# TensorE's weight offsets of the expert stage: loaded a ring at a time instead of one per tile

## The chip, the cores and the metric

The kernel runs on one core of one Trainium2 chip. The metric is the device time of one execution in microseconds (us). Of the kernel before, three runs took 441.75, 442.22 and 440.1 us; the median is 441.75 us.

## The reference

One transformer-like block over 16 batches of 512 tokens of 128 values. Cut to what matters here:

```python
mod = (_silu(L0_c) @ L0_wmod).reshape(16, 6, 1, -1)        # sa, ca, ga, sb, cb, gb
h = _layernorm(x) * (1 + ca) + sa
x = x + ga * attention(h)                 # Q = K = V = h @ Wq + bq, softmax over 512 keys
h = _layernorm(x) * (1 + cb) + sb
route = sigmoid(h @ Wr + br)              # 8 experts, each token goes to the best one
for e in range(8):
    y = gelu(h @ W1[e], approximate=False) @ W2[e]         # 128 -> 512 -> 128
    out = out + mask_e * y
x = x + gb * out * max_prob
```

The reference computes every expert for every token and masks. The kernel computes only the chosen expert: it sorts the tokens by expert first, so the expert that a block of tokens needs is known only when the kernel runs.

## The kernel before, in words

The first part (up to about 250 us in the profile) is the attention with the router. It scatters each token's row to a DRAM table in which each expert has a region of its own. VectorE then counts the tokens of each expert and makes a plan of 71 tiles of 128 rows (`TILES`). The plan is two small integer rows in SBUF, with one word per tile and one word ahead of them for "tile -1": `tile_row` is the row of the table where the tile starts, and `tile_weights` is the column where its expert's weights start in `w1_hi`, `w1_lo` and `w2_sb`. The last operation of the plan raises the semaphore `plan_ready` (line 1074).

The second part, the expert stage, is the place of the change. SyncE's queue loads the rows of the tiles into a ring of 12 buffers (`RING`, `load`, lines 388 to 395; the first 12 before that at line 398). For a tile TensorE does four things: `flip_rows` transposes the rows (line 593); ScalarE and VectorE split the result in a high and a low part (`f_hi` line 788, `f_lo` line 1082); `up` multiplies with W1 in three matmuls of 512 columns (lines 604 to 606); ScalarE applies the gelu (line 796); `flip_gelu` transposes it in four pieces (line 617); VectorE copies it (`probs_t`, line 1091); `down` multiplies with W2, four fp32 matmuls that appear as eight in the trace (line 630). VectorE gates the result and adds the residual (lines 1099 to 1105) and GpSimd scatters it to the output (line 1206).

These steps are laid out in slots, one slot per tile, written by hand: in the slot of tile k, TensorE flips the rows of tile k+2, does `up` of k+1, `flip_gelu` of k and `down` of k-1. The order of the lines is the order on the engine. `ffn_slots` (lines 289 to 297) writes slots -2 to 11 out, then makes a hardware loop of four iterations (`Fori(1, 5)`) with 12 slots each, and writes slots 60 to 71 out. Every engine runs the same frame with its own slot.

The matmuls of `up` and `down` take their weights from a column that depends on the tile's expert. The column is in a register of TensorE's sequencer, the part of the engine that reads the program, does register work and waits, and hands matmuls to the array. `load_weight` (lines 572 to 577) loads one word of `tile_weights` into a register; it stands between `up` and `flip_gelu` in every slot. `load_weights_of` (lines 579 to 584) loads several neighbouring words with one load instruction. It is used where registers can't be carried over: 2 words ahead of the first slot, and 3 words (tiles k-1, k, k+1) at the start of each loop iteration and behind the loop. In both, each loaded value is followed by a register operation and an assertion that check its bounds.

A second wait of one instruction, and the address arithmetic of a matmul with a register in its address, are instructions of the sequencer as well. Line 261 is the helper through which such waits pass.

Of the kernel before, what the change touches and what calls it, by code (L numbers as in the profile page):

```python
# [24 lines left out]
def adaln_block(nc, x_in, Wq, bq, Wr, br, W1, W2, c_in, wmod, out):  # L25
    B, S, H = x_in.shape
    E, _, F = W1.shape
    J = S // P
    KF = F // P
# [6 lines left out]
    TILES = N // P + E - 1  # L36
    RING = 12
# [7 lines left out]
    with ExitStack() as ctx:  # L45
        def sb(name, shape, dt=F32):
            return ctx.enter_context(nc.sbuf_tensor(name, shape, dt))
# [109 lines left out]
        tile_weights = sb("tile_weights", [1, TILES + 1], I32)  # L157
# [129 lines left out]
        FFN_FROM, FFN_TO = 1, (TILES - 2) // RING  # L287
# [11 lines left out]
        def real_tile(t):  # L299
            return not isinstance(t, int) or 0 <= t < TILES  # L300
# [6 lines left out]
        def fill_tails(eng, engine_type, experts):  # L307

            eng.wait_ge(tails_ready, 1)
            _, firsts = nc.values_load_multi_w_load_instructions(  # L310
                tail_row[0:1, experts[0]:experts[-1] + 1], engines=[engine_type],
                min_val=0, max_val=(E - 1) * REGION + N)
            for first in firsts:
                eng.dma_start(rows_dram[bass.ds(first, P), :], pad_rows[:]).then_inc(tails_filled, 16)
# [3 lines left out]
        def _(sp):  # L318
# [43 lines left out]
            def slot(i, k):  # L362
# [16 lines left out]

            sp.wait_ge(plan_ready, 1)  # L380
            _, first_rows = nc.values_load_multi_w_load_instructions(  # L381
                tile_row[0:1, 1:1 + RING], engines=[mybir.EngineType.SP], min_val=0, max_val=E * REGION)

# [26 lines left out]
        def _(pe):  # L410
# [156 lines left out]
            nc.tensor.matmul(side[1][:, 0:E], ones[:], seen[:], start=True, stop=True).then_inc(counts_ready, 1)  # L567


            weights = {}  # L570

            def load_weight(i, k):
                t = RING * i + k
                if not real_tile(t):
                    return
                at = slice(t + 1, t + 2) if isinstance(t, int) else bass.ds(t + 1, 1)
                weights[k] = pe.value_load(tile_weights[0:1, at], min_val=0, max_val=(E - 1) * F)

            def load_weights_of(i, first, count):
                t = RING * i + first  # L580
                _, regs = nc.values_load_multi_w_load_instructions(
                    tile_weights[0:1, bass.ds(t + 1, count)], engines=[mybir.EngineType.PE],
                    min_val=0, max_val=(E - 1) * F)
                weights.update(zip(range(first, first + count), regs))

            def flip_rows(i, k):
                t = RING * i + k
                if not real_tile(t):
                    return
                pe.wait_ge(rows_loaded[k % RING], 16 * (i + k // RING + 1))  # L590

                wait(pe, f_split, t - 1)
                nc.tensor.transpose(side[k % 2][:, 0:P], rows[:, k % RING, 0:H], ident[:]).then_inc(f_flipped, 1)  # L593

            def up(i, k, weights):
                t = RING * i + k
                if not real_tile(t):
                    return
                w = weights[k]
                pe.wait_ge(f_split, t + 1)  # L600

                wait(pe, gelu_done, t - 1)
                o = scores[k % 2][:]
                nc.tensor.matmul(o, f_lo[:, k % 2, :], w1_hi[:, bass.ds(w, F)], start=True, stop=False)  # L604
                nc.tensor.matmul(o, f_hi[:, k % 2, :], w1_lo[:, bass.ds(w, F)], start=False, stop=False)  # L605
                nc.tensor.matmul(o, f_hi[:, k % 2, :], w1_hi[:, bass.ds(w, F)], start=False, stop=True  # L606
                                 ).then_inc(up_done, 1)

            def flip_gelu(i, k):
                t = RING * i + k  # L610
                if not real_tile(t):
                    return
                pe.wait_ge(gelu_done, t + 1)

                wait(pe, gelu_t_ready, t - 1)
                for f in range(KF):
                    last = nc.tensor.transpose(flipped[k % 2][:, f * P:(f + 1) * P],  # L617
                                               probs[:, k % 2, f * P:(f + 1) * P], ident[:])
                last.then_inc(gelu_flipped, 1)

            def down(i, k, weights):
                t = RING * i + k
                if not real_tile(t):
                    return
                w = weights[k]
                pe.wait_ge(gelu_t_ready, t + 1)

                wait(pe, gated_ready, t - 1)
                for f in range(KF):
                    last = nc.tensor.matmul(mixed[k % 2][:, 0:H], probs_t[:, k % 2, f * P:(f + 1) * P],  # L630
                                            w2_sb[:, bass.ds(w + f * H, H)],
                                            start=(f == 0), stop=(f == KF - 1))
                last.then_inc(down_done, 1)

            def ffn_slot(i, k):
                if isinstance(i, int) and k == -2:
                    load_weights_of(0, 0, 2)
                elif isinstance(i, int) and k == RING * FFN_TO or not isinstance(i, int) and k == 0:
                    load_weights_of(i, k - 1, 3)
                flip_rows(i, k + 2)  # L640
                up(i, k + 1, weights)
                load_weight(i, k + 2)
                flip_gelu(i, k)
                down(i, k - 1, weights)

            pe.wait_ge(plan_ready, 1)
            pe.wait_ge(w1_split, E)
            pe.wait_ge(w2_loaded, 16)
            ffn_slots(pe, ffn_slot)


# [587 lines left out]
```

## Time and profile before

| | |
|---|---|
| median of 3 runs | 441.75 us (440.1 to 442.22) |
| the profiled execution | 441.75 us |
| its span, first to last instruction | 440.0 us |
| TensorE busy | 373.5 us (85%) |
| VectorE, ScalarE, GpSimd busy | 307.5, 234.1, 212.4 us |
| mean granted TensorE clock | 0.953 |
| expert stage, first to last matmul | about 266.5 to 431 us |

The profiled execution took 1.75 us more than its span; that rest lies outside the instructions. "PE" is TensorE's array, "PEld" its weight load, "DVE" VectorE, "ACT" ScalarE, "POOL" GpSimd, "SP" SyncE; a name with a q behind it (PEldq, SPq) is that engine's sequencer. "issue" as the reason for an idle time says that the engine waited for nothing that the profile shows.

### The profile page before, as it was taken

The numbers are of one execution on the slowest core, as the hardware profiler recorded it, in microseconds if no ns is written. First come the engines' busy times: TensorE is split into PE (matmuls) and PEld (weight loads), VectorE is DVE, ScalarE is ACT, GpSimd is POOL, SyncE is SP. The second block draws the span as 40 slices with busy tenths as digits, with TensorE's granted clock in tenths as the row PEclk, the third lists the DMA queues.
The fourth block names the chain that finished last, engine by engine and source line by source line (L and its number), as shares of the span: only waits on it lengthen the run. The fifth ranks groups of instructions, "written<-read, shape, count | busy, mean of one in ns | idle before, by whom it ended". The sixth has DMA issues, their size and how long they took to land. (4 is left out here: it accounts for less than half of the span.)

```text
span 440.0 us, 11043 instructions
## 1 busy us (share of the span) xinstructions
PE 373.5 (85%) x2606; PEld 316.1 (72%) x2607; DVE 307.5 (70%) x1253; ACT 234.1 (53%) x522; POOL 212.4 (48%) x288
## 2 busy tenths in 40 slices
PE   3799999898998989989984407999999999999991
PEld 2587787777776777767874305988979889788891
DVE  5489987887779777977776522766767667666671
ACT  2598876876778666866753112433434333333330
POOL 4045775456554565547456720444434444344442
PEclk9999999999999999999998556999999999999996
DMA  3471133222432234222274257343444434334100
GB/s 91 114 229 60 29 106 133 96 83 86 132 121 80 75 120 132 95 70 75 103 213 177 90 202 217 103 132 98 121 110 130 121 92 123 115 98 137 44 31 6
DMA packets 29992, 48.28 MB, mean 110 GB/s; under 512 B 5088, under 2 KB 19587, under 8 KB 29968
## 3 DMA queue, kind: packets, MB, share of 16 engines
q1 hardware_dynamic: 22448, 30.20, 24.5%
q0 software_dynamic: 6368, 16.92, 10.3%
q10 hardware_dynamic: 1152, 0.87, 0.6%
q8 instruction: 11, 0.18, 0.2%
q14 instruction: 13, 0.11, 0.1%
HBM read 29.26 MB, written 19.17 MB: 110 GB/s over the span
## 5 line engine op out<-in xcount | busy, mean ns | idle before, releaser
L1206 POOL DMA_INDIRECT out_dram<-y_out,tokens x71 | 69.8, 983 | 107.4 <-DVE y_out L1105 90.3
L1179 POOL DMA_INDIRECT sorted_rows<-payload,slots x64 | 65.1, 1017 | 66.3 <-DVE slots L990 32.2
L630 PE MATMUL mixed<-w_sb,probs_t 128*128 x568 | 75.2, 275 | 0.8 <-DVE probs_t L1091 0.6
L491 PE MATMUL mixed<-v_sb,probs_t 128*128 128x128 f32 x512 | 69.7, 279 | 2.1 <-ACT probs_t L713 1.4
L1091 DVE COPY probs_t<-flipped 128x512 f32<-128x512 f32 x71 | 49.1, 691 | 30.7 <-PE flipped L617 27.4
L630 PEld LDWEIGHTS mixed<-w_sb,probs_t 128*128 128x128 f32 x568 | 69.0, 192 | 1.1 <-issue 1.1
L491 PEld LDWEIGHTS mixed<-v_sb,probs_t 128*128 128x128 f32 x512 | 62.1, 191 | 4.3 <-ACT probs_t L713 3.1
L705 ACT ACTIVATE probs<-scores,neg_max 128x512 f32<-128x512 f32 x64 | 44.1, 689 | 37.3 <-DVE neg_max L885 31.2
L788 ACT ACTIVATE f_hi<-side 128x128 fp32r<-128x128 f32 x71 | 19.7, 277 | 76.8 <-PE side L593 69.0
L796 ACT ACTIVATE probs<-scores 128x512 f32<-128x512 f32 x71 | 42.4, 597 | 33.2 <-PE scores L606 30.0
L882 DVE TENSOR_REDUCE row_max<-scores 128x1 f32<-128x512 f32 x64 | 43.8, 685 | 9.4 <-PE scores L468 9.2
L713 ACT ACTIVATE probs_t<-flipped 128x512 f32<-128x512 f32 x64 | 37.9, 595 | 19.3 <-remote 18.7
L617 PEld LDWEIGHTS flipped<-ident,probs 128*128 128x128 f32 x284 | 35.2, 141 | 11.8 <-issue 3.1
L617 PE MATMUL flipped<-ident,probs 128*128 128x128 f32 x284 | 43.3, 275 | 0.2
L478 PE MATMUL flipped<-ident,probs 128*128 128x128 f32 x256 | 39.9, 278 | 3.6 <-ACT probs L705 3.1
L478 PEld LDWEIGHTS flipped<-ident,probs 128*128 128x128 f32 x256 | 30.4, 146 | 12.5 <-ACT probs L705 10.1
L593 PE MATMUL side<-ident,rows 128*128 128x128 f32 x71 | 20.3, 286 | 21.0 <-DMA rows<-sorted_rows 16.9
L466 PE MATMUL scores<-q_hi,q_lo 128*128 128x512 f32 x64 | 36.0, 562 | 0.0
L604 PE MATMUL scores<-w_hi,f_lo 128*128 x71 | 34.9, 492 | 0.1
L1082 DVE TENSOR_TENSOR f_lo<-side,f_hi 128x128 fp32r<-128x128 f32 x71 | 20.2, 285 | 17.9 <-ACT f_hi L788 17.9
L1099 DVE TENSOR_TENSOR gated<-mixed,rows 128x128 f32<-128x128 f32 x71 | 20.7, 292 | 14.6 <-PE mixed L630 11.9
L1164 POOL TENSOR_SCALAR payload<-gate,route_max 128x128 f32<-128x128 f32 x64 | 23.5, 379 | 15.2 <-DVE route_max L962 14.2
(136 smaller groups left out, 744.1 us busy)
## 6 DMA issues: line engine op xcount, KB each, us to landing
rows<-sorted_rows SPq DMA_DIRECT2D x71, 194.0 KB, 2.4
x_raw<-in_L_attn_inputs_dram SPq DMA_DIRECT2D x16, 256.0 KB, 2.6
x_res<-in_L_attn_inputs_dram SPq DMA_DIRECT2D x16, 256.0 KB
gate<-stored_gates SPq DMA_DIRECT2D x32, 64.0 KB
w_raw<-in_L_ffn_W_dram SPq DMA_DIRECT2D x1, 2048.0 KB, 9.9
out_dram<-y_out,tokens POOLq DMA_INDIRECT x71, 2.7
sorted_rows<-payload,slots POOLq DMA_INDIRECT x64
sorted_rows<-pad_rows SPq DMA_DIRECT2D x5, 194.0 KB
```

The source lines that it names most:

```text
L466: nc.tensor.matmul(o, q_lo[:, b.p, mine], q_hi[:, b.p, :], start=True, stop=False)
L478: last = nc.tensor.transpose(flipped[j % 2][:, k * P:(k + 1) * P], probs[:, j % 2, k * P:(k + 1) * P], ident[:])
L491: last = nc.tensor.matmul(mixed[j % 2][:, 0:H], probs_t[:, j % 2, k * P:(k + 1) * P], v_sb[:, b.p, k, :], start=(k == 0), stop=(k == J - 1))
L617: last = nc.tensor.transpose(flipped[k % 2][:, f * P:(f + 1) * P], probs[:, k % 2, f * P:(f + 1) * P], ident[:])
L630: last = nc.tensor.matmul(mixed[k % 2][:, 0:H], probs_t[:, k % 2, f * P:(f + 1) * P], w2_sb[:, bass.ds(w + f * H, H)], start=(f == 0), sto ...
L705: nc.scalar.activation(probs[:, j % 2, :], scores[j % 2][:], ACT.Exp, bias=neg_max[:, c:c + 1], scale=SCALE, accum_out=den[:, c:c + 1]).th ...
L713: nc.scalar.activation(probs_t[:, j % 2, :], flipped[j % 2][:], ACT.Copy).then_inc(probs_t_ready, 1)
L796: nc.scalar.activation(probs[:, k % 2, :], scores[k % 2][:], ACT.Gelu).then_inc(gelu_done, 1)
L882: nc.vector.tensor_reduce(row_max[:, c:c + 1], scores[j % 2][:], AX_X, ALU.max, negate=True).then_inc(max_found, 1)
L1091: nc.vector.tensor_copy(probs_t[:, k % 2, :], flipped[k % 2][:]).then_inc(gelu_t_ready, 1)
L1179: nc.gpsimd.indirect_dma_start(rows_dram, bass.IndirectOffsetOnAxis(ap=slots[:, c:c + 1], axis=0), payload[:, b.p, j, :], None).then_inc(s ...
L1206: nc.gpsimd.indirect_dma_start(out_rows, bass.IndirectOffsetOnAxis(ap=tokens[:, k % RING:k % RING + 1], axis=0), y_out[:, k % RING, :], No ...
```

## The change

All offsets that a stretch of slots needs are loaded with one load instruction at the head of the stretch: 16 words (tiles -1 to 14) ahead of slot -2, 14 words (tiles -1 to 12 of the iteration) at slot 0 of each of the four loop iterations, and 12 words (tiles 59 to 70) behind the loop. The load of one word in every slot is gone. The values are the same, and so is every matmul.

```diff
-            def load_weight(i, k):
-                t = RING * i + k
-                if not real_tile(t):
-                    return
-                at = slice(t + 1, t + 2) if isinstance(t, int) else bass.ds(t + 1, 1)
-                weights[k] = pe.value_load(tile_weights[0:1, at], min_val=0, max_val=(E - 1) * F)
-
             def load_weights_of(i, first, count):
                 t = RING * i + first
                 _, regs = nc.values_load_multi_w_load_instructions(
                     tile_weights[0:1, bass.ds(t + 1, count)], engines=[mybir.EngineType.PE],
                     min_val=0, max_val=(E - 1) * F)
-                weights.update(zip(range(first, first + count), regs))
+                return dict(zip(range(first, first + count), regs))
...
+            weights = {}
+
             def ffn_slot(i, k):
+                if not isinstance(i, int) and k == 0:
+                    weights.update(load_weights_of(i, -1, RING + 2))
                 if isinstance(i, int) and k == -2:
-                    load_weights_of(0, 0, 2)
-                elif isinstance(i, int) and k == RING * FFN_TO or not isinstance(i, int) and k == 0:
-                    load_weights_of(i, k - 1, 3)
+                    weights.update(load_weights_of(0, -1, RING + 4))
+                if isinstance(i, int) and k == RING * FFN_TO:
+                    weights.update(load_weights_of(0, k - 1, TILES - k + 1))
                 flip_rows(i, k + 2)
                 up(i, k + 1, weights)
-                load_weight(i, k + 2)
                 flip_gelu(i, k)
                 down(i, k - 1, weights)
```

## Rows read from the trace of the kernel before

**Rows 1.** The page: TensorE's busy tenths in 40 slices of 11 us.
```profile
PE   3799999898998989989984407999999999999991
```

**Rows 2.** A window: start:end, length, busy (count) of PE, PEld, DVE, ACT, POOL, clock, DMA.
```profile
300.00:320.00 20.00, 20.00 (x153) 18.38 (x152) 14.33 (x48) 8.47 (x19) 8.84 (x9) 1.00 0.41 114
```

**Rows 3.** Who waited for whom, TensorE, 295 to 431 us: total, times, longest.
```profile
PE side L593 <- issue: 4.1, 5, 0.9
```

**Rows 4.** The chain of waits (start us, us, what) at the loop's entry, first return and exit.
```profile
295.80 0.59 issue
...
322.83 0.91 issue
323.74 0.32 PE side L593
...
325.03 0.10 issue
325.13 0.65 PE flipped L617 x4
...
405.72 0.94 issue
```

**Rows 5.** The block load's line at one return (duration ns min/median/max, first and last start).
```profile
L581 PEldq FUSED_REGOPS  x3: 146/151/151, 322.7 to 323.3; - x3
L581 PEldq SEQ_ASSERT  x3: 18/18/18, 322.9 to 323.5; - x3
L581 PEldq TENSOR_LOAD <-tile_weights x1: 782/782/782, 321.8 to 321.8; - x1
```

**Rows 6.** The loop's own line on TensorE's sequencer at that return.
```profile
L293 PEldq COMPARE_BRANCH  x1: 235/235/235, 321.4 to 321.4; - x1
```

**Rows 7.** The load of one word, line 577, over the whole span.
```profile
L577 PEldq TENSOR_LOAD <-tile_weights x71: 296/301/402, 266.5 to 423.4; - x71
```

**Rows 8.** VectorE's timeline in one slot; lines 604 and 630 in that slot.
```profile
319.18 0.28 DVE L1082 TENSOR_TENSOR f_lo<-side,f_hi 128x128 fp32r<-128x128 f32 x1
319.83 0.69 DVE L1091 COPY probs_t<-flipped 128x512 f32<-128x512 f32 x1 [0.37 <-PE flipped L617]
...
L604 PEldq FUSED_REGOPS  x1: 42/42/42, 319.5 to 319.5; - x1
...
L604 PE MATMUL scores<-w_hi,f_lo x1: 476/476/476, 320.6 to 320.6; 128*128 x1
...
L630 PEldq ALU_OP  x1: 32/32/32, 320.8 to 320.8; - x1
```

**Rows 9.** Block loads of 4, 12 and 2 words (lines 310, 381, 581), the 12's checks.
```profile
L310 SPq TENSOR_LOAD <-tail_row x1: 507/507/507, 250.7 to 250.7; - x1
...
L381 SPq FUSED_REGOPS  x12: 147/147/157, 260.9 to 263.7; - x12
...
L381 SPq TENSOR_LOAD <-tile_row x1: 4886/4886/4886, 256.0 to 256.0; - x1
...
L581 PEldq TENSOR_LOAD <-tile_weights x1: 1965/1965/1965, 256.0 to 256.0; - x1
```

**Rows 10.** Windows around the end of the kernel, and the first of the stage (columns as rows 2).
```profile
430.99:433.10 2.11, 0.03 (x1) 0.00 (x0) 0.64 (x3) 0.00 (x0) 1.51 (x2) 1.00 0.02 1
433.30:439.00 5.70, 0.00 (x0) 0.00 (x0) 0.00 (x0) 0.00 (x0) 0.25 (x1) 0.50 0.00 0
...
266.54:272.60 6.06, 5.39 (x16) 4.12 (x17) 1.65 (x5) 2.20 (x6) 0.00 (x0) 0.50 0.96 298
```

**Rows 11.** The chain again: the same four transposes in three slots.
```profile
270.93 0.85 PE flipped L617 x4
...
275.24 0.44 PE flipped L617 x4
...
277.38 0.44 PE flipped L617 x4
```

**Rows 12.** TensorE's timeline: the first matmul of the stage.
```profile
266.54 0.48 PE L593 MATMUL side<-ident,rows 128*128 128x128 f32 x1 [16.28 <-DMA rows<-sorted_rows]
```

More of the change, by code:

```diff
@@ L567, in _ @@
             nc.tensor.matmul(side[1][:, 0:E], ones[:], seen[:], start=True, stop=True).then_inc(counts_ready, 1)
-            weights = {}
-            def load_weight(i, k):
-                t = RING * i + k
-                if not real_tile(t):
-                    return
-                at = slice(t + 1, t + 2) if isinstance(t, int) else bass.ds(t + 1, 1)
-                weights[k] = pe.value_load(tile_weights[0:1, at], min_val=0, max_val=(E - 1) * F)
             def load_weights_of(i, first, count):
```

## The prediction

> **What bounds the kernel now.** I read the page first. TensorE is busy in nine tenths or more of every slice of the expert stage but the first [rows 1]. In a window inside the loop it is busy 20.00 of 20.00 us with the clock at 1.00 [rows 2], so between the loop's ends its array is the bound. The view of who waited for whom then shows where it is not: five times the first matmul of a slot waited on "issue", 4.1 us together [rows 3]. The chain of waits places them: 0.59 us at the entry of the loop, 0.91 at its first return (the two others look like it, 0.82 us each) and 0.94 behind it [rows 4]. These are the five places where the block load of 3 words stands. The view by line of that load gives the reason. At the first return TensorE's sequencer takes the branch at 321.4 (0.235 us) [rows 6], starts the load at 321.8, needs 0.782 us for it, and then does a register operation and an assertion per word, at 322.7 and, two words on, at 323.3 [rows 5]. The array runs out of handed-out work at 322.83 and gets the next transpose at 323.74 [rows 4]. It idles because its sequencer reads and checks registers and can hand out nothing in between.
>
> **The change, part by part.**
>
> *Removed:* 71 loads of one word, 0.301 us each [rows 7], each with its checks of 0.15 and 0.02 us [rows 5]. With the gaps between them I count 0.75 us of the sequencer per slot. Inside a stretch that is off the path, since the array is never idle there [rows 2]. What hides it is the sequencer's lead: the address operation of `up` starts at 319.5, its matmul at 320.6 [rows 8]. I looked for what sets this lead, for if it were free to grow, the change would win. The operation at 319.5 comes right behind the end of `f_lo` (319.18 + 0.28 = 319.46), and it carries that wait. So VectorE renews the lead in each slot, not the speed of the sequencer. The next operation that waits is the one of `down` at 320.8, for `probs_t`, which ended at 319.83 + 0.69 = 320.52 [rows 8]. Without the load it can go 0.28 us earlier, and no more. So the sequencer reaches each block load some 0.25 us earlier: -0.25 us at five places. Behind the block, the first slot now has the single load between `up` and `flip_gelu`, and there the transposes come 0.10 us late and take 0.65 us instead of 0.44 [rows 4, 11]: this goes, -0.3 us at five places.
>
> *Added:* words in the block. In the loop 14 for 3 at four places, behind it 12 for 3, ahead of it 16 for 2.
> - Checks: at TensorE their starts are 0.6 us apart over two words, 0.30 us a word, rounded [rows 5]; SyncE's twelve take 2.8 us over eleven, 0.255 us [rows 9]. I take 0.286, nearer to TensorE's own. 11 more words make 3.15 us, 9 more 2.57 us.
> - The load of 14 words is not in the trace. One word takes 0.301, three take 0.782 us at TensorE, 0.24 us for each further word [rows 5, 7]; four words take 0.507 us at SyncE, 0.127 us a word; twelve took 4.886 us, 0.407 us a word, in another stretch [rows 9]. I take 0.18 us, between the nearest two: 14 words 2.52 us, 1.74 more than now; 12 words 2.16 us, 1.38 more. The ends for 14 words are 1.78 and 5.70 us.
>
> A page of the Trainium skill gives a price too: "Runtime: NRT & Kernel Launch", section "Instruction fetch mechanics", puts a register's load at about 200 ns even in bulk (it speaks of loads from HBM, here the words are in SBUF). By that, 14 words would take 2.8 us and the whole sum would be 1.4 us more. The rows lie on both sides of it.
>
> All of this is on the path. The idle time of 0.91 us at a return becomes 0.91 + 1.74 + 3.15 - 0.25 = 5.55 us. The whole slot stands behind it on TensorE, and so do ScalarE, VectorE and GpSimd, which wait for its results. The next rows are in the ring of 12 by then, so nothing else is late.
>
> *The clock.* An idle time of 5.5 us is new in this stage, where the longest such stall was 0.94 us [rows 4]. At the end of the kernel the last matmul runs out just behind 430.99; the granted clock is still 1.00 up to 433.1 and 0.50 from 433.3 on, so it fell 2.2 us later. After the long wait ahead of the stage it stayed at 0.50 over a window of 6.06 us with 5.39 us of matmuls [rows 10]. At 0.50, the 1.2 GHz level, four transposes took 0.85 us instead of 0.44 [rows 11]: half the speed. I expect the clock to fall at each of the five places and to be low for some time behind it: between 0 and the 6.06 us of that window I take 4.0. Half of it is lost: 2.0 us a place (0 to 3.0).
>
> *Ahead of the stage* TensorE starts its block at 256.0, as SyncE does. TensorE's 2 words took 1.965 and SyncE's 12 took 4.886 us [rows 9]; a line through both gives 0.29 us a word and 1.38 us ahead, 6.05 us for 16. With 16 checks (4.58) and 0.25 us to the first transpose that is 256.0 + 10.9 = 266.9 us, 0.3 us behind the 266.54 at which the rows landed [rows 12]. The wait for the rows hides the rest. The ends are 0, and at the 0.98 us a word of the two-word load 15.7 + 4.6 + 0.25 us, which is 276.5, +10 us.
>
> **Sum.** In the loop 4 x (1.74 + 3.15 + 2.0 - 0.25 - 0.3) = 25.4 us; behind it 1.38 + 2.57 + 2.0 - 0.55 = 5.4 us; ahead 0.3 us: +31.1 us. The profiled execution took 441.75 us (its span 440.0 and 1.75 around it), which is also the median of the runs. 472.8, so I say 473 us.
>
> **The rivals.**
> - *Stalls only.* The clock does not fall, or is back before it costs. For it: it fell behind the last work of the kernel, which is not a pause between full stretches [rows 10]. The sum loses 5 x 2.0: 463 us, and 459 with the load at 0.127 us a word.
> - *Dear words.* Each word of a block costs what the 12 paid, 0.407 us [rows 9]: +3.18 us at four places and +2.72 at the fifth, 488 us; or the block ahead of the stage is 10 us late: 483 us. Against: both prices are from one moment, 256 us, and in the loop three words took 0.782 us.
> - *The lead grows (the other side).* With 0.75 us less to do in a slot, the sequencer runs ahead over 12 slots by up to 9 us, more than the block's 0.5 for branch and hand-over + 2.52 + 4.0 + 0.25 = 7.3 us. Then all five stalls go, 4.1 us, and with them the slow transposes behind each, 0.3 us: 436 us. It decides from the point where the matmuls already handed out last as long as the block. Against: the waits of [rows 8] tie the sequencer to `f_lo` and `probs_t` of its own slot, so its lead at the branch stays near 1.4 us (321.4 to 322.83).
> - *A lead of two slots.* A middle case: the sequencer gets two slots ahead, 2 x 2.14 = 4.3 us (275.24 to 277.38 is one slot [rows 11]), and stops. Of the block's 7.3 us 3.0 stay, 2.55 less than my 5.55 at each of five places: 460 us. The lead of 1.1 us in [rows 8] speaks against it. The Trainium skill speaks for it: "Advanced Engine Details and Errata", section "Engine Queue Depths", gives TensorE a queue of 64 instructions, and two slots with 16 matmuls and 16 weight loads each would fill it.
> - *It does not do what it says.* The block is split into single loads again when the program is built, or its words cost next to nothing: 442 us.
>
> **How the numbers follow.** Forecast 0.60, with its own range 464 to 483 (the load at 0.127 or 0.24 us a word is -3.6 or +4.4 us, the low clock at 2 or 6 us -5 or +5 us). Stalls only 0.15; dear words 0.14; a lead of two slots 0.03; the lead grows 0.04; not as said 0.04. The range 459 to 486 leaves out the two last and the dearest. A difference under 0.5% (2.2 us) is about what a measurement of this kernel can't tell from none. Faster 0.04, the same 0.04, slower 0.92.
>
> **What would show it.** In the profile after: the "issue" times of the chain at 5 to 6 us in the loop and 4 to 5 us behind it; the line of the block load with 14 words at 1.8 to 3.4 us and checks 0.286 us apart; the granted clock at 0.50 for some microseconds behind each; windows inside the loop fully busy at 2.14 us a slot; the first transpose near 266.9 us; the address operation of `up` still right behind `f_lo`. I am wrong if the idle times stay under 2 us, or if the matmuls handed out ahead of the branch last longer than 1.8 us.

## The result, and the profile after

The changed kernel takes 466.0 us (median of four runs, 464.69 to 466.62), the kernel before 441.49 us: the ratio is 1.056, with a 95% interval of 1.053 to 1.059. It is 24.5 us slower. Forecast were 473 us, 31 us slower.

The page of the profiled execution must be read with care: its span is 439.9 us, 23 to 25 us less than those of all timed runs (462.8 to 465.1). The difference lies in the attention stage, which the change does not touch. The same window of it in three traces, kernel before, changed kernel, and the changed kernel profiled a second time (window, busy and count of PE, PEld, DVE, ACT, POOL, clock, DMA share, GB/s):

```profile
100.00:140.00 40.00, 35.77 (x256) 29.17 (x257) 31.93 (x148) 28.44 (x65) 22.48 (x35) 1.00 0.30 94
```
```profile
100.00:140.00 40.00, 39.23 (x299) 34.36 (x298) 37.99 (x175) 33.36 (x77) 25.20 (x42) 1.00 0.32 109
```
```profile
100.00:140.00 40.00, 36.35 (x262) 29.72 (x262) 32.52 (x150) 28.95 (x66) 22.25 (x35) 1.00 0.29 97
```

TensorE does 299 matmuls in 40 us in the one execution, 256 and 262 in the others. So the first profile of the changed kernel is an outlier in a stage of no concern here, and I read the change from the expert stage alone. There both profiles of the changed kernel agree. The view of who waited for whom on TensorE, first profile:

```profile
PE side L586 <- issue: 20.6, 5, 4.6
```

It answers [rows 3]: again five stalls of the same kind, 20.6 us in place of 4.1. The chain of waits at the first loop return and behind the loop, against [rows 4]:

```profile
305.39 4.56 issue
...
402.24 2.92 issue
```

The other three are 4.37, 4.37 and 4.35 us. The line of the block load at that return and at its other two kinds of place (14, 16 and 12 words), against [rows 5]:

```profile
L574 PEldq FUSED_REGOPS  x14: 146/146/151, 305.7 to 309.4; - x14
...
L574 PEldq TENSOR_LOAD <-tile_weights x1: 1452/1452/1452, 304.2 to 304.2; - x1
...
L574 PEldq TENSOR_LOAD <-tile_weights x1: 3604/3604/3604, 233.2 to 233.2; - x1
...
L574 PEldq TENSOR_LOAD <-tile_weights x1: 859/859/859, 400.7 to 400.7; - x1
```

At the return the load takes 1.45 us. Then 14 register operations follow, the first at 305.7, the last at 309.4: 3.7 us over 13 words, 0.285 us a word. Of the 5.4 us from the start of the load to the end of the checks a good quarter is the load; the checks are the rest. The array still had handed-out work until 305.39, so it sat idle for little more than the time of the checks. Windows ahead of, behind and well behind a stall show the clock (third figure from the right), against [rows 10]:

```profile
284.00:304.00 20.00, 20.00 (x150) 18.21 (x149) 14.51 (x49) 8.14 (x19) 8.84 (x9) 1.00 0.43 122
...
309.95:313.18 3.23, 3.23 (x11) 2.69 (x12) 0.57 (x2) 0.87 (x2) 0.00 (x0) 0.50 0.00 0
313.30:330.00 16.70, 16.70 (x127) 15.27 (x126) 11.89 (x40) 6.67 (x16) 6.87 (x7) 1.00 0.36 100
...
341.90:347.30 5.40, 5.40 (x20) 4.67 (x21) 1.78 (x6) 1.15 (x3) 0.00 (x0) 0.50 0.00 0
```

Between the stalls the array is busy without a gap, as before. Behind each stall it works for 3.2 to 5.7 us at a granted clock of 0.50: 5.7, 3.2, 5.5, 3.3 and 3.4 us at the five places, 21 us in all, of which half is lost.

And the sequencer in a slot inside the loop, against [rows 8] (timeline of VectorE, then the address operation of `up`, now line 597):

```profile
299.61 0.28 DVE L1078 TENSOR_TENSOR f_lo<-side,f_hi 128x128 fp32r<-128x128 f32 x1
...
L597 PEldq FUSED_REGOPS  x1: 42/42/42, 299.9 to 299.9; - x1
...
L597 PE MATMUL scores<-w_hi,f_lo x1: 482/482/482, 301.0 to 301.0; 128*128 x1
```

The lead of this operation is the 1.1 us of before, though the sequencer has one load less to do in each slot: it still comes right behind `f_lo`.

### The profile page after: what moved, and what is told of

It reads as the page before. It is cut to its first block and busy times, and to the rows that moved or that the text cites. A ratio compares the mean times of both kernels' runs of the same rounds, so it can differ in the third digit from the quotient of the medians.

```text
span 439.9 us, 10960 instructions
## 1 busy us (share of the span) xinstructions
PE 371.1 (84%) x2606; PEld 324.9 (74%) x2607; DVE 308.7 (70%) x1253; ACT 232.9 (53%) x522; POOL 210.1 (48%) x288
## 5 line engine op out<-in xcount | busy, mean ns | idle before, releaser
L623 PE MATMUL mixed<-w_sb,probs_t 128*128 x568 | 78.0, 282 | 0.1
L623 PEld LDWEIGHTS mixed<-w_sb,probs_t 128*128 128x128 f32 x568 | 72.2, 199 | 0.3 <-issue 0.3
L586 PE MATMUL side<-ident,rows 128*128 128x128 f32 x71 | 21.0, 296 | 37.2 <-issue 20.6
L610 PEld LDWEIGHTS flipped<-ident,probs 128*128 128x128 f32 x284 | 37.5, 147 | 10.7 <-issue 1.4
L586 PEld LDWEIGHTS side<-ident,rows 128*128 128x128 f32 x71 | 10.7, 150 | 38.6 <-issue 21.5
L597 PE MATMUL scores<-w_hi,f_lo 128*128 x71 | 36.8, 518 | 0.2 <-DVE f_lo L1078 0.2
L478 PEld LDWEIGHTS flipped<-ident,probs 128*128 128x128 f32 x256 | 31.2, 145 | 6.0 <-ACT probs L701 2.2
```

Of the source, the lines that this page charges most:

```text
L478: last = nc.tensor.transpose(flipped[j % 2][:, k * P:(k + 1) * P], probs[:, j % 2, k * P:(k + 1) * P], ident[:])
```

## The experiments

All ratios are against the kernel before, run on the same chip between the runs of the experiment; where a difference in us is given, it is against that median (440.3, 440.9 or 439.6 us in the three groups of runs).

**The changed kernel once more.**

> The changed kernel once more, unchanged. Its timed runs had spans of 462.8 to 465.1 us, but the profiled execution has a span of 439.9 us: its attention stage, which the change does not touch, took 12.3 us a batch where the profiled execution of the kernel before took 14.3. Theory: the attention stage has two ways of running, drawn anew for each execution, and the expert stage alone carries the change (about +24.5 us). Then the time is 464 to 467 us again, the five issue stalls are 4.4 (four) and 2.9 us (one), and the attention stage of the new profile takes about 14.3 us a batch. Rival: the change itself makes the attention stage faster and something outside the trace makes it slow again in the timed runs; then the new profile has 12.3 us a batch again.

466.03 us, ratio 1.059 (1.055 to 1.062), +25.7. The five stalls are 4.38, 4.49, 4.40, 4.46 and 2.92 us. The view of who waited for whom in its attention stage has two rows that the trace of before has too (on its own lines 713 and 937), and the first profile of the changed kernel lacks:

```profile
ACT probs_t L709 <- remote: 18.5, 10, 2.1
DVE logit L933 <- remote: 15.7, 10, 2.1
```

Ten times in this window of 220 us ScalarE and VectorE each wait some 2 us, for something that the profile does not name. So the attention stage can run in two ways, and the change is not in it. What decides between them stays open; of thirteen profiled executions in this study one ran the quick way.

**The block loads without their bounds checks.**

```diff
                 _, regs = nc.values_load_multi_w_load_instructions(
                     tile_weights[0:1, bass.ds(t + 1, count)], engines=[mybir.EngineType.PE],
-                    min_val=0, max_val=(E - 1) * F)
+                    min_val=0, max_val=(E - 1) * F,
+                    skip_runtime_bounds_check_because="owner is clamped to E - 1 on VectorE")
```

> The changed kernel with the bounds checks of the block loads left out (no register operation and no assertion per word). Theory: a block of 14 costs the sequencer 1.41 us for the load and 14 x 0.286 = 4.0 us for the checks; without the checks the idle time at a loop return falls from 4.4 to about 0.4 us, the clock does not fall, and the time is 437 to 440 us, under the kernel before. Rival 1: the load of the words is what the array waits for; then the idle time stays at 3 us or more and the time over 455 us. Rival 2: the checks run beside the load; then nothing changes, 466 us.

436.64 us, ratio 0.991 (0.988 to 0.994): faster than the kernel before. The chain at the first return, and the line of the load, which has no register operations left:

```profile
322.05 0.38 issue
...
L574 PEldq TENSOR_LOAD <-tile_weights x6: 877/1392/3628, 255.4 to 400.9; - x6
```

The load takes as long as before (1.39 us in the median), the stall falls from 4.4 to 0.38 us, and the mean granted clock is 0.955. Nearly the whole slowdown goes with the checks: their 68 words at the five places in the path cost 68 x 0.286 = 19.4 us themselves, and the clock that falls behind such stalls the rest.

**The kernel before without bounds checks.** The same edit in the kernel before, its single loads included.

> The kernel before (one load per slot, blocks of 3 at the five places) with the bounds checks left out in all of these loads. Theory: the idle time of 0.6 to 0.9 us at the five places loses 3 x 0.286 = 0.86 us and goes nearly to nothing, the slow start behind it shrinks by 0.1 to 0.3 us: 5 us in all, 435 to 438 us. Rival: in the kernel before the branch and the load set the idle time and the checks are covered; then it stays within 1 us of 441.5.

434.38 us, ratio 0.986 (0.983 to 0.990), -5.9. No stall over 0.25 us is left at the five places. Without the checks of three words the stalls of before are gone.

**Idle matmuls ahead of the block load.**

```diff
             def ffn_slot(i, k):
+                if not isinstance(i, int) and k == 0 or isinstance(i, int) and k == RING * FFN_TO:
+                    wait(pe, gated_ready, RING * i + k - 2)
+                    for _ in range(10 if k == 0 else 7):
+                        nc.tensor.matmul(mixed[1][:, 256:512], ident[:], w2_sb[:, 0:256], start=True, stop=True)
```

> The changed kernel with idle matmuls handed out ahead of the block load: 10 fp32 matmuls of 256 columns (0.427 us each at 2.4 GHz, 4.3 us) in each of the four loop iterations and 7 behind the loop (3.0 us); their results are not used. They fill the time in which the array waited for the block. Theory: the low clock behind each stall costs about 10 us in all (21 us of work at half speed); with the array busy the granted clock stays at 1.00 from the start of the stage on, the issue stalls go to under 0.5 us, and the time is 454 to 458 us. Rival 1: the clock costs nothing beside the stall; then 464 to 467 us. Rival 2: TensorE's queue takes only some ten pairs of weight load and matmul ahead (the lead seen in the trace); then the block starts only when most of the idle matmuls are done, the stalls stay at 2 us or more, and the time is over 470 us.

469.11 us, ratio 1.065 (1.062 to 1.068). The theory missed. The chain at the first return and the block load's line there:

```profile
328.34 4.32 PE mixed L634 x20
332.66 1.87 issue
...
L574 PEldq TENSOR_LOAD <-tile_weights x1: 1468/1468/1468, 328.7 to 328.7; - x1
```

The branch was at 326.65, but the block load began at 328.7: the sequencer had to wait for room before it could hand out all 20 idle pairs of weight load and matmul. At the start of the block load exactly 16 weight loads had not started yet, at each of the five places. So 16 pairs can wait ahead of the array, not more. That put the block 1.7 us later than it could be, and left stalls of 1.8 us. The second rival had the mechanism, but took some ten pairs for the limit and set stalls and time a little too high. And the clock fell behind three of these four stalls in the loop (1.79, 1.75 and 1.74 us), not behind the fourth (1.87), nor behind the last (0.85 us). Windows behind the stall of 1.79 us and behind that of 1.87 us:

```profile
302.40:305.60 3.20, 3.20 (x14) 2.80 (x14) 1.54 (x5) 0.50 (x3) 0.00 (x0) 0.50 0.00 0
...
334.60:345.00 10.40, 10.40 (x76) 9.31 (x77) 6.60 (x22) 4.37 (x10) 2.95 (x3) 1.00 0.27 76
```

**Fewer and longer idle matmuls.** 5 (behind the loop 3) fp32 matmuls of 512 columns into the whole bank, at the same place.

> As the kernel with idle matmuls ahead of the block, but with fewer and longer ones: 5 fp32 matmuls of 512 columns (10 pairs of weight load and matmul, 0.43 us a pair, 4.3 us) in each loop iteration and 3 (2.6 us) behind the loop. In the run with 20 pairs the block load began each time when exactly 16 weight loads had not started yet, so I now take it that 16 pairs can wait ahead of the array. Theory: with 10 pairs and the 8 of the last down the block starts at most 0.3 us late, the idle time goes to under 0.6 us, the clock stays at 1.00 and the time is the changed kernel's less what the low clock cost (21 us of work at half speed, 10 us): 455 to 459 us. Rival: the low clock costs nothing beside the stall: 465 us or more.

457.78 us, ratio 1.037 (1.032 to 1.042), +16.9. The changed kernel had +24.5 in its first group of runs and +25.7 in its second, so this one is 7.6 to 8.8 us faster. The waits and the clock of the whole rest of the stage:

```profile
PE side L586 <- issue: 2.3, 5, 0.6
```
```profile
273.00:447.00 174.00, 170.94 (x1163) 144.64 (x1161) 106.88 (x347) 59.25 (x136) 67.80 (x69) 1.00 0.33 92
```

The clock is at 1.00 throughout. At the places this kernel spends 4 x 4.3 + 2.6 = 19.8 us on idle matmuls and 2.3 us idle, 22.1 us, the changed kernel 20.6. It has 1.5 us more of that and is 7.6 to 8.8 us faster, so the low clock cost about 9 to 10 us. By the trace of the changed kernel half of 21 us was 10.5.

**One stall split in two.**

```diff
                 if not isinstance(i, int) and k == 0:
-                    weights.update(load_weights_of(i, -1, RING + 2))
+                    weights.update(load_weights_of(i, -1, 7))
+                if not isinstance(i, int) and k == 5:
+                    weights.update(load_weights_of(i, 6, 7))
```

> The changed kernel with the block of 14 words of each loop iteration split in two: 7 words at slot 0 and 7 at slot 5, the same number of words and checks. Only the length of one stall changes. By the parts measured so far (7 words: load 0.78 to 1.1 us, checks 2.0 us, cover 1.64 us) the stalls are about 1.8 us at slot 0 and 1.3 us at slot 5, 3.1 us an iteration in place of 4.4, of which the cover used twice explains the difference. Theory: a stall of 4.4 us makes the clock fall, one of under 2 us hardly does, so most of the low time in the loop goes too: 455 to 459 us. Rival: only the sum of the idle time counts and the clock is low as long as before (about 20 us behind the start of the stage); then 460 to 464 us.

The four executions took 468.25, 470.26, 469.99 and 458.0 us, with a mean granted clock of 0.931, 0.927, 0.927 and 0.952. They lie 12 us apart, so no one ratio describes this kernel. In the profiled one (468.25 us) the eight stalls in the loop are 2.12 to 2.35 us. The clock fell behind six of them, each time for 3.4 us, and not behind the first two, of 2.14 and 2.35 us. Windows behind the second stall (2.35 us) and the third (2.20 us):

```profile
312.00:326.40 14.40, 14.40 (x110) 13.13 (x108) 10.00 (x32) 5.84 (x13) 5.39 (x6) 1.00 0.37 102
330.30:333.40 3.10, 3.10 (x14) 2.88 (x13) 1.53 (x5) 0.59 (x2) 0.00 (x0) 0.50 0.00 0
```

The execution of 458.0 us was not profiled. Its mean clock is near the 0.955 and 0.956 of the kernels in which the clock did not fall in the loop; that it was faster because the clock stayed up is likely, but not shown. The expectation missed: the stalls were longer than I had worked out, because the second load of 7 words took 1.71 us and the first 1.09.

```profile
L574 PEldq TENSOR_LOAD <-tile_weights x1: 1091/1091/1091, 325.3 to 325.3; - x1
...
L574 PEldq TENSOR_LOAD <-tile_weights x1: 1712/1712/1712, 339.8 to 339.8; - x1
```

The same number of words, from word 12i the one, from word 12i + 7 the other. The loads of the next kernel show the same.

**Loads of four words, without checks.**

```diff
-                    load_weights_of(i, k - 1, 3)
+                    load_weights_of(i, k - 1, 4)
...
-                load_weight(i, k + 2)
+                if k % 4 == (2 if isinstance(i, int) and k < RING * FFN_TO else 1) and k > -2:
+                    load_weight(i, k + 2)
```

Here `load_weight` loads four words, from tile k + 2 on.

> The kernel before without bounds checks, and with its loads in groups of four words: 4 in place of 3 at the loop's start and behind it, then one load of 4 every fourth slot in place of one word in every slot. The traces so far gave 0.30 us for one word, 0.78 for 3, 0.86 for 12, 1.40 for 14. Theory: a load handles four words at a time, at about 0.27 us a group, and the one to three that are left over singly at 0.24 to 0.27 each (12 is three groups, 14 is three groups and two words, 3 is three single words). Then a load of 4 takes 0.3 to 0.4 us, less than one of 3, and the time is 432 to 435 us, within 1 us of the version with singles (434.4). Rival: the time grows with the number of words and the 12-word load was quick for another reason; then a load of 4 takes 0.95 us or more and the time is 435 to 437 us.

432.37 us, ratio 0.981 (0.977 to 0.984), -8.5. That is within the expected 432 to 435 us, but 2 us below the version with single loads (-5.9), where within 1 us was expected; no run here shows where these 2 us come from. The loads ahead of the loop (from words 5, 9, 13) and in its last iteration (from multiples of four):

```profile
L580 PEldq TENSOR_LOAD <-tile_weights x3: 1002/1005/1019, 272.4 to 289.6; - x3
...
L580 PEldq TENSOR_LOAD <-tile_weights x3: 328/332/448, 356.0 to 370.5; - x3
```

Four words take 0.33 us from a multiple of four and 1.00 us from elsewhere; one word takes 0.30 us. The theory had the fours, but not that the start counts. With this the loads of all kernels fall in line: from a multiple of four, 0.27 us for each four words and 0.24 to 0.27 us for each word left over (3 words 0.78, 7 words 1.09, 12 words 0.86, 14 words 1.35 to 1.47); from elsewhere 0.24 us for each (4 words 1.00, 7 words 1.71).

**16 words in the block, of which 14 are used; no checks.**

> The version with block loads and no checks, with 16 words in each block of the loop in place of 14 (two more than are used). It tells apart two ways of pricing a load. Theory from the traces so far: words are fetched four at a time (0.27 us a group) where the load starts at a multiple of four words, and what is left over singly (0.24 us each): 14 words are three groups and two singles, 1.35 to 1.47 us; 16 words are four groups, 1.1 to 1.2 us, so a bigger load is the shorter one, and the idle time at a loop return goes from 0.36 to 0.1 us or less. Time 435.5 to 437. Rival: a word costs about 0.1 us however many there are; then 16 words take 1.6 us, the idle time 0.55 us, and the time 437 to 438.5.

433.54 us, ratio 0.986 (0.984 to 0.988), -6.0 where the block of 14 had -3.7. The line of the load in the loop:

```profile
L574 PEldq TENSOR_LOAD <-tile_weights x4: 1134/1186/1211, 292.0 to 370.8; - x4
```

Two words more, and 0.2 us less: fetched by fours, as the theory had it. The time is 2 us less than the lowest that I had expected (of which 0.7 us is this group's lower reading of the kernel before); where the rest comes from stays open. No stall over 0.25 us is left.

**The loads ahead of the loop put right.** The version with fours, with one block of 16 words ahead of the first slot, no checks.

> The version with groups of four words and no checks, with the loads ahead of the loop (four words each from words 1, 5, 9 and 13, three of which took 1.00 us within the stage where those from multiples of four took 0.33) replaced by the one block of 16 words from word 0 ahead of the first slot. Theory: there the array waits for the rows for 10 us, which covers the block (3.5 us), and the loads of 1.0 us in the slots were covered by the matmuls: 431 to 433 us, no difference from 432.4 beyond 1 us. Rival: the loads from an odd word slowed the start of the stage; then 430 us or less.

431.39 us, ratio 0.982 (0.979 to 0.984), -8.2. No difference from the version with fours: loads of 1.0 us inside a stretch are covered.

**The single loads put back beside the blocks.**

> The changed kernel with the 71 loads of one word put back into the slots, beside the block loads. It measures what their removal gave. Theory: they are covered inside a stretch; they take 0.25 us of lead at each of the five places and delay the first slot behind them by up to 0.3 us, part of which the low clock hides: 466 + 1 to 3 us, 467 to 469 us, and the array begins the stall 1.4 us behind the branch in place of 1.64. Rival: the sequencer's 0.75 us per slot is partly on the path; then 71 x 0.1 us or more, over 472 us.

466.08 us, ratio 1.058 (1.054 to 1.061), +25.2. The expectation of +1 to 3 us missed on the low side: no difference from the changed kernel can be measured. The stalls in the loop are 4.42 to 4.61 us (4.35 to 4.56 without), the one behind it 3.63 (2.92). So the lead is smaller by 0.1 to 0.2 us at four places and by 0.7 us at the fifth, 1 us in all, and the low time behind the last stall was 3.4 us in this trace and 6.1 in that of the changed kernel's second profile, which gives as much back. Removing 71 loads with their checks from the slots gave nothing that can be measured.

**The change outside the loop only.**

```diff
                 if isinstance(i, int) and k == -2:
-                    load_weights_of(0, 0, 2)
-                elif isinstance(i, int) and k == RING * FFN_TO or not isinstance(i, int) and k == 0:
+                    load_weights_of(0, -1, RING + 4)
+                elif isinstance(i, int) and k == RING * FFN_TO:
+                    load_weights_of(i, k - 1, TILES - k + 1)
+                elif not isinstance(i, int) and k == 0:
                     load_weights_of(i, k - 1, 3)
...
-                load_weight(i, k + 2)
+                if not isinstance(i, int):
+                    load_weight(i, k + 2)
```

> The change made only outside the loop: the block of 16 words ahead of the stage and the block of 12 behind the loop, both with checks; the loop keeps its block of 3 and its load per slot. Theory: the places add up. Ahead of the stage the block is covered by the wait for the rows (0 us); behind the loop the stall goes from 0.94 to about 3 us and the clock falls for 3 to 7 us of work, +3 to +5 us in all: 443.5 to 446 us. The other +20 us of the change then belong to the four iterations. Rival: the 16 words ahead of the stage, which the changed kernel's own profile can't be compared on, cost microseconds; then 447 us or more.

444.68 us, ratio 1.012 (1.010 to 1.014), +5.1. The chain behind the loop:

```profile
403.00 3.57 issue
```

The stalls in the loop are those of before, and the clock is low once, behind this one. The places add up: +5 us here, and about +20 us for the four in the loop.

## Why the prediction was right, and where its sizes were off

*The direction and the mechanism held.* The array is the bound between the loop's ends; the sequencer can hand out nothing while it reads and checks words; the words moved from where they were covered to where they are not. The kernel without checks (-3.7 us) and the one with singles put back (no difference) show both halves.

*Checks, 3.15 and 2.57 us a place:* right. 0.285 us a word in the trace.

*The load of 14 and 12 words, 2.52 and 2.16 us:* this is the term that was mis-sized. It took 1.35 to 1.47 and 0.86 us, even less than my lower end of 1.78 for 14. So the stalls, expected at 5 to 6 us in the loop and 4 to 5 us behind it, were 4.4 to 4.6 and 2.9 us, and the time came out near the low end of 464 to 483 us. I put a price per word between two rows, and the rows belonged to one mechanism with a step in it. [Rows 5] was a load of three words, all left over, [rows 9] one of four, and the one of twelve started from word 1. That four words took less time than three, 0.507 against 0.782 us, if on two engines, stood in [rows 5, 9]; I read it as a spread of prices, and it was the sign that the price is not per word. It makes 4 x 1.1 + 1.3 = 5.7 of the 6.6 us by which the forecast was too high.

*The clock, 2.0 us a place:* right in size, 10 us forecast, 9 to 10 and 10.5 us by two ways. The 4.0 us of low time behind it were taken out of a range of 0 to 6.06 us; that they met the 4.2 us measured on average is partly luck. The clock fell behind all five stalls in both profiles. When it falls came out otherwise: [rows 10] had 2.2 us from the end of the work, but in the stall from 305.39 to 309.95 the clock was still at 1.00 over the window 305.50:309.70, and it was low only in the work behind. The low time swings from one stall to the next, 3.2 to 6.1 us of work.

*The lead, -0.25 us a place:* right. At the first return the branch is at 303.75 and the array runs out at 305.39, 1.64 us; before it was 1.40. The reason held too: the waits of [rows 8], not the amount of work in a slot, tie the sequencer. The last experiment but one says how little this is worth.

*The slow start, -0.3 us a place:* more than that. The time beyond a slot's 2.137 us behind the stalls, less the stall and the loss by the clock, went from about 3.8 us in all to 1.0: -0.55 us a place. (Left out of the 3.8 are 0.9 us that the kernel before lost in the fourth iteration to a late `probs_t`, at no place of the change.)

*Ahead of the stage, +0.3 us:* nothing. The block took 3.6 us for the load (6.05 expected, probably for the same reason as above) and was done 2.4 us before the rows landed, at 241.6 us against 244.0 in the first profile.

With the measured sizes the sum is 31.1 - 5.7 - 0.3 - 1.3 + 0.5 = 24.3 us; the two readings of the change were 24.5 and 25.7 us.

*The rivals.* Stalls only: the clock did fall. Dear words: the other way. The lead grows: it did not. A lead of two slots: 16 pairs are one slot, and the run with 20 idle pairs shows the limit. The Trainium skill's "Advanced Engine Details and Errata", section "Engine Queue Depths", gives 64 instructions, and by it the cover could have reached two slots. Here 16 pairs of weight load and matmul, 32 instructions, were the most; this case's measurement decides for its kind of matmul. The Trainium skill's "Runtime: NRT & Kernel Launch", section "Instruction fetch mechanics", has about 200 ns for a register's load. The single words here took 0.24 us each, so for those the trace agrees roughly, and for words fetched by fours, 0.27 us for all four, it does not. Not as said: the block stands in the trace as one load, and the time moved.

## What to carry to other kernels

Put sequencer work (register loads, bounds checks, branches) where the array has matmuls waiting, a little in each slot, and count it per word: in this kernel a checked word cost 0.29 us for its check, as much as a single load itself. A block of such work at the head of a loop body is exposed as far as it lasts longer than the matmuls already handed out, which was 1.4 to 1.7 us here. Behind a stop of the array of some 2 us or more count the low clock as well; here it came behind most of them. Loads in groups of four words from a multiple of four, spread over the slots, and without checks where the data are clamped already, made this kernel 431.4 to 432.4 us, about 2% faster than before; leaving out the checks alone gave 5.9 of the 8.2 to 8.5 us.

## What the runs showed of the hardware that I had not expected

A register load of four words from a multiple of four words takes 0.33 us, hardly more than one word (0.30), and a third of four words from elsewhere (1.00); 16 words (1.13 to 1.21 us) are quicker than 14 (1.35 to 1.47 in the changed kernel). With 20 idle pairs of weight load and matmul (14 behind the loop) to hand out, TensorE's sequencer went on to the block load only when 16 pairs had not started yet, at each of five places. The clock fell to 0.50 behind stalls of as little as 1.74 us, but not behind all of that length (stalls of 1.87, 2.14 and 2.35 us passed), and in no trace behind one of 0.99 us or less.
